# Sinkhorn normalisation of a router: log-sum-exp rounds against rounds of matrix scaling by matmul and reciprocal

**Profile.** How to read it: one execution, slowest core, us unless ns; L and a number is a source line. 1 busy time by engine, 2 the same in 40 slices (tenths; PEclk the granted TensorE clock), 3 DMA queues, 4 the chain that set the end, 5 groups by cost and what they waited for, 6 DMA issues and landing times. The chain is left out here.

```text
span 455.9 us, 7655 instructions; the slowest of 8 cores (450.5 to 455.9 us)
## 1 busy us (share of the span) xinstructions
PE 339.3 (74%) x2790; PEld 266.0 (58%) x2790; DVE 261.3 (57%) x547; ACT 209.6 (46%) x490; POOL 166.5 (37%) x114
## 2 busy tenths in 40 slices
PE   1477779827718999999999348897165855789996
PEld 0233456714417888888888225565024643689996
DVE  3344554267793154453431488974656764889863
ACT  2135655034533565665643123665226751555631
POOL 2003246132510166566530275643433130346520
PEclk9987755655956999999999756998569885889999
DMA  6999200049800259999600191400041304044000
GB/s 187 298 325 296 85 1 0 1 115 285 308 0 2 93 173 284 300 304 316 197 2 2 34 290 50 140 1 1 1 139 34 107 0 138 1 140 139 1 1 22
DMA packets 36004, 54.89 MB, mean 120 GB/s; under 512 B 2548, under 2 KB 26624, under 8 KB 35840
## 3 DMA queue, kind: packets, MB, share of 16 engines
q1 hardware_dynamic: 35440, 54.16, 38.6%
q10 hardware_dynamic: 528, 0.24, 0.3%
HBM read 54.17 MB, written 0.23 MB: 119 GB/s over the span
## 5 line engine op out<-in xcount | busy, mean ns | idle before, releaser
L710 POOL TENSOR_TENSOR w_first<-w_staged,w_first 128x1024 f16<-128x1024 f32 x32 | 67.6, 2128 | 100.3 <-ACT w_first L701 100.3
L1598 POOL TENSOR_TENSOR m_split<-m_staged,m_split 128x1024 f16<-128x1024 f32 x24 | 50.9, 2124 | 54.3 <-ACT m_split L1591 54.3
L1207 PE MATMUL ex_yb<-w_second,ex_h 128*128 128x256 f32 x256 | 59.2, 384 | 0.3 <-DVE ex_yf L1101 0.3
L1207 PEld LDWEIGHTS ex_yb<-w_second,ex_h 128*128 128x128 f32 x256 | 47.4, 190 | 6.3 <-issue 0.5
L1195 PE MATMUL ex_hid<-ex_xT,w_first 128*128 128x128 f16 x768 | 48.0, 225 | 0.9 <-ACT ex_xT L1142 0.8
L1195 PEld LDWEIGHTS ex_hid<-ex_xT,w_first 128*128 128x128 f16 x768 | 45.4, 101 | 3.6 <-issue 3.4
L1152 ACT ACTIVATE ex_h<-ex_hid,b 128x128 f32<-128x128 f32 x128 | 36.5, 368 | 20.1 <-PE ex_hid L1195 20.1
L1101 DVE TENSOR_TENSOR ex_yf<-ex_yb,b 128x256 f32<-128x256 f32 x16 | 6.8, 425 | 56.5 <-PE ex_yb L1207 56.5
L1106 DVE SCALAR_TENSOR_TENSOR ex_y<-ex_yf,ex_slot_gate,ex_y 128x256 f16<-128x256 f32 x16 | 28.6, 1785 | 9.3 <-ACT ex_y L1166 9.3
L2128 PE MATMUL ex_z<-hT,m_split 128*128 128x224 f16 x192 | 25.4, 272 | 4.1 <-DVE ex_p L2054 4.1
L1591 ACT ACTIVATE m_split<-m_staged 128x1024 f16<-128x1024 f32 x24 | 24.8, 1047 | 6.7 <-PEq L101 3.6
(11 more groups left out here) (363 smaller groups left out, 744.1 us busy)
## 6 DMA issues: line engine op xcount, KB each, us to landing
w_staged<-in_w SPq DMA_DIRECT2D x16, 1024.0 KB, 8.4
w_second<-in_w SPq DMA_DIRECT2D x16, 1024.0 KB, 10.5
m_staged<-in_m_w SPq DMA_DIRECT2D x24, 512.0 KB, 6.4
b<-in_b SPq DMA_DIRECT2D x1, 2048.0 KB, 12.5
xa_wl<-in_w0l SPq DMA_DIRECT2D x1, 768.0 KB, 10.4
rows<-in_rows SPq DMA_DIRECT2D x1, 608.5 KB, 9.5
route_wkv<-in_w1kv SPq DMA_DIRECT2D x1, 576.0 KB, 5.6
xa_ctx<-in_ctx SPq DMA_DIRECT2D x2, 281.2 KB
```

Of the source, the lines that this page charges most:

```text
L710: eng.tensor_tensor(core.w_first[:, e % RING, 1, at], core.w_staged[:, e % STAGES, at], core.w_first[:, e % RING, 0, at], ALU.subtract).th ...
L1207: last = pe.matmul(yb[0:SLOTS, 0:D], h[:, e % 2, f, :], core.w_second[:, e % RING, f * D:(f + 1) * D], start=(f == 0), stop=(f == FC - 1))
L1598: eng.tensor_tensor(core.m_split[e][:, 1, n, :], core.m_staged[:, e % M_STAGED, n, :], core.m_split[e][:, 0, n, :], ALU.subtract).then_inc ...
```

**Starting point.**

| what | value |
|---|---|
| time, median of 3 | 458.38 us |
| the profiled execution's own time | 457.71 us |
| its span (slowest core, core 6; cores 450.5 to 455.9) | 455.9 us |
| busy PE / DVE / ACT / POOL | 74% / 57% / 46% / 37% |
| granted TensorE clock 106 to 129 us, mean | 0.80 |
| granted TensorE clock 129 to 138 us | 0.50 |
| granted TensorE clock 140 to 144 us, 144 to 145, 145 to 160 us | 0.50, 0.77, 1.00 |
| PE busy 146 to 160 us / 160 to 240 us | 13.92 of 14 / 80 of 80 us |

**Task.**

```python
def _sinkhorn(logits, n_iters=6, tau=1.0):        # logits: (b, e, n)
    t = logits / tau
    for _ in range(n_iters):
        t = t - logsumexp(t, axis=-2, keepdims=True)   # over the experts
        t = t - logsumexp(t, axis=-1, keepdims=True)   # over the tokens
    return exp(t)

gate_logits = einsum('bnd,ed->ben', x, gate_query)
affinity = _sinkhorn(gate_logits / exp(log_temp))
gates, idx = top_k(affinity, CAP)                 # CAP = 64 of the tokens
expert_in = take_along_axis(x[:, None, :, :], idx[..., None], axis=2)
h = gelu(einsum('becd,edf->becf', expert_in, w1) + b1[None, :, None, :])
expert_out = einsum('becf,efd->becd', h, w2) + b2[None, :, None, :]
out = zeros_like(x).at[..., idx].add(gates[..., None] * expert_out)
```

**Patch.** The first round stays in logarithms, on tokens x experts (112 x 32) instead of 32 x 128, and ends as a matrix `kernelT` (32 x 112, exponentials against the row's maximum), which TensorE transposes into `kernel`. Rounds two to six each take two float32 matmuls of two columns and two reciprocals (v = 1 / (kernelT' u), u = 1 / (kernel' v), with a large constant that puts u of the other batch element to zero). The affinity is kernel times v, transposed, times u. The gate queries are loaded once instead of once for each batch element into a zeroed tile. The events of the context have new places: on PE the four `cT` stand ahead of the first transpose of the rounds, a `k` behind each of rounds 3 to 6 of the reference (i = 2 to 5), and the other ten behind the rounds and ahead of the transposes of `place`; ACT makes `wh` and all events behind its last work for the rounds; on DVE four `cT` and two `k` stand in the rounds, four events in the top-k, and eight behind it.

```diff
@@ -289,18 +290,15 @@
                   .then_inc(mask_in, 16)
                 sp.dma_start(core.rows[:, 4:NROWS], inp["rows"][:, 4:NROWS].broadcast_to([128, NROWS - 4])).then_inc(rows_in, 16)
                 sp.dma_start(wo[:], inp["w0o"].rearrange("(c p) n -> p c n", p=128)).then_inc(wo_in, 16)
-                sp.wait_ge(zeroed, 2)
-                for b in range(B):
-
-                    sp.dma_start(core.gate_query[:, :, b, b * E0:(b + 1) * E0],
-                                 inp["gate_query"].rearrange("(c p) n -> p c n", p=128)).then_inc(gate_query_in, 16)
+                sp.dma_start(core.gate_query[:], inp["gate_query"].rearrange("(c p) n -> p c n", p=128))\
+                  .then_inc(gate_query_in, 16)
                 for e in range(STAGES):
                     load_first(core, sp, e)
                 for e in range(RING):
                     load_second(core, sp, e)
                 for e in range(STAGES, RING):
                     load_first(core, sp, e)
-                sp.wait_ge(gate_query_in, 16 * B)
+                sp.wait_ge(gate_query_in, 16)
 
             @block.gpsimd
             def _(pool):
...
@@ -719,12 +716,15 @@
 
 
 
-ACT_PAUSE = {n + 1: event for n, event in enumerate(CTX_EVENTS) if n + 1 < 3 * SINKHORN}
-DVE_PAUSE = {n + (2 if event[0] == "cT" else 3): event for n, event in ACT_PAUSE.items()}
-ACT_LAST = CTX_EVENTS[len(ACT_PAUSE):]
-DVE_LEFT = [event for n, event in DVE_PAUSE.items() if n >= 3 * SINKHORN] + ACT_LAST
-DVE_BEFORE_TOP = [event for event in DVE_LEFT if event[0] == "v"][:1]
-DVE_LAST = [event for event in DVE_LEFT if event not in DVE_BEFORE_TOP]
+CTX_WITH_FIRST = [event for event in CTX_EVENTS if event[0] == "cT"]
+CTX_BEHIND = {2: ("k", 0, 0), 3: ("k", 0, 1), 4: ("k", 0, 2), 5: ("k", 0, 3)}
+CTX_LATE = [event for event in CTX_EVENTS if event not in CTX_WITH_FIRST and event not in CTX_BEHIND.values()]
+
+DVE_AFTER_V = {1: ("cT", 0, 0), 2: ("cT", 1, 0)}
+DVE_AFTER_U = {1: ("cT", 0, 1), 2: ("cT", 1, 1), 4: ("k", 0, 0), 5: ("k", 0, 1)}
+DVE_LEFT = [event for event in CTX_EVENTS if event not in DVE_AFTER_V.values() and event not in DVE_AFTER_U.values()]
+DVE_AFTER_TOP = {2 * n: event for n, event in enumerate(DVE_LEFT[:4])}
+DVE_LAST = DVE_LEFT[4:]
 FRONT_BANKS = 5
 VW = HD1 + 1
 DIAGONAL = 128 + PAD
...
@@ -882,10 +880,21 @@
         ones = st.sb("ones", [BE, S])
         logits = st.bank("logits")
         xTb, placeb = st.bank("xTb"), st.bank("placeb")
...
+        tTb, affTb, upb = xTb[0:BE, 0:S], placeb[0:BE, 4 * BE:4 * BE + S], xTb[0:BE, S:S + B]
+        vpb, kernelb = logits[0:S, BE:BE + B], placeb[0:S, 2 * BE:3 * BE]
+        others = core.col("others", 0, B, parts=BE)
...
+        def by_batch(a):
+
+            return a.rearrange("p (b e) -> p b e", e=E0)
+
         with nc.Block() as block:
 
             @block.sync
...
@@ -930,50 +935,51 @@
                 dve.wait_ge(hi_ready, 1)
                 dve.tensor_tensor(core.norm_lo[:], xn[:], core.norm_hi[:], ALU.subtract)
                 dve.wait_ge(logits_written, 1)
-                dve.wait_ge(tscale, 1)
-                step(dve.tensor_scalar(rows[:, 0:S], logits[0:BE, 0:S], invt[:], None, ALU.mult))
-
-                def pause(n):
-                    if n in DVE_PAUSE:
-                        prep.dve(dve, DVE_PAUSE[n])
-
-                by3 = by_expert[:].rearrange("p (k e) -> p k e", e=E0)
-                for i in range(SINKHORN):
-
-                    step(dve.transpose(by_expert[:], rows[:]))
-                    step(dve.tensor_reduce(m[:], by3, AX.X, ALU.max))
-                    dve.tensor_tensor(by3, by3, widen(m[:], 2, E0), ALU.subtract).then_inc(t_ready, 1)
-                    pause(3 * i)
-                    dve.wait_ge(e_ready, i + 1)
-                    dve.tensor_reduce(s[:], e[:].rearrange("p (k e) -> p k e", e=E0), AX.X, ALU.add).then_inc(s_ready, 1)
-                    pause(3 * i + 1)
-                    dve.wait_ge(l_ready, i + 1)
-                    step(dve.tensor_tensor(by3, by3, widen(ln[:], 2, E0), ALU.subtract))
-
-                    step(dve.transpose(rows[:], by_expert[:]))
-                    dve.tensor_reduce(um[:], rows[:, 0:S], AX.X, ALU.max, negate=True).then_inc(u_ready, 1)
-                    pause(3 * i + 2)
-                    dve.wait_ge(ul_ready, i + 1)
-                    last = dve.tensor_scalar(rows[:, 0:S], rows[:, 0:S], um[:], ul[:], ALU.add, ALU.subtract)
-                    if i < SINKHORN - 1:
-                        step(last)
-                    else:
-                        last.then_inc(u_ready, 1)
-
-
-                for event in DVE_BEFORE_TOP:
-                    prep.dve(dve, event)
-                dve.wait_ge(aff_ready, 1)
-
-                step(dve.tensor_copy(left[:], aff[:]))
+                first = by_batch(logits[0:S, 0:BE])
+                step(dve.tensor_reduce(m[:], first, AX.X, ALU.max))
+                dve.tensor_tensor(by_batch(d[:]), first, widen(m[:], 2, E0), ALU.subtract).then_inc(d_ready, 1)
+                dve.wait_ge(e_ready, 1)
+                dve.tensor_reduce(s[:], by_batch(e[:]), AX.X, ALU.add).then_inc(s_ready, 1)
+                dve.wait_ge(l_ready, 1)
+                dve.scalar_tensor_tensor(out=by_batch(t[:]), in0=by_batch(d[:]), scalar=invt[:], in1=widen(ln[:], 2, E0),
+                                         op0=ALU.mult, op1=ALU.subtract).then_inc(t_ready, 1)
+                dve.wait_ge(tT_written, 1)
+                dve.tensor_reduce(um[:], tTb, AX.X, ALU.max, negate=True).then_inc(um_ready, 1)
+                dve.wait_ge(kernelT_ready, 1)
+                step(dve.tensor_scalar(first_u[:], others, us[:], None, ALU.add))
+                dve.reciprocal(u[:], first_u[:]).then_inc(u_ready, 1)
+                for i in range(1, SINKHORN):
+
+                    dve.wait_ge(vp_written, i)
+                    dve.reciprocal(v[:], vpb).then_inc(v_ready, 1)
+                    if i in DVE_AFTER_V:
+                        prep.dve(dve, DVE_AFTER_V[i])
+                    if i == SINKHORN - 1:
+                        dve.wait_ge(v_ready, i)
+                        dve.wait_ge(kernel_ready, 1)
+                        dve.tensor_tensor(by_batch(scaled[:]), by_batch(kernel[:]), widen(v[:], 2, E0), ALU.mult)\
+                           .then_inc(scaled_ready, 1)
+
+                    dve.wait_ge(up_written, i)
+                    dve.reciprocal(u[:], upb).then_inc(u_ready, 1)
+                    if i in DVE_AFTER_U:
+                        prep.dve(dve, DVE_AFTER_U[i])
+
+                dve.wait_ge(u_ready, SINKHORN)
+                step(dve.tensor_reduce(u1[:], u[:], AX.X, ALU.add))
+                dve.wait_ge(affT_written, 1)
+                step(dve.tensor_scalar(aff[:], affTb, u1[:], None, ALU.mult))
                 for r in range(CAP // 8):
-                    step(dve.max(best[:], left[:]))
-                    step(dve.match_replace(left[:], best[:], left[:], -1.0))
+                    of = left if r else aff
+                    step(dve.max(best[:], of[:]))
+                    step(dve.match_replace(left[:], best[:], of[:], -1.0))
+                    if r in DVE_AFTER_TOP:
+                        prep.dve(dve, DVE_AFTER_TOP[r])
                 step(dve.tensor_scalar(taken[:], left[:], 0.0, None, ALU.is_lt))
                 step(dve.tensor_tensor_scan(order[:], ones[:], taken[:], 0.0, ALU.mult, ALU.add))
                 step(dve.tensor_tensor(order[:], order[:], taken[:], ALU.mult))
-                dve.tensor_scalar(order[:], order[:], -1.0, None, ALU.add).then_inc(aff_ready, 1)
-                dve.tensor_tensor(taken[:], aff[:], taken[:], ALU.mult).then_inc(aff_ready, 1)
+                dve.tensor_scalar(order[:], order[:], -1.0, None, ALU.add).then_inc(order_ready, 1)
+                dve.tensor_tensor(taken[:], aff[:], taken[:], ALU.mult).then_inc(order_ready, 1)
                 for event in DVE_LAST:
                     prep.dve(dve, event)
                 dve.wait_ge(place_written, 2)
@@ -983,29 +989,22 @@
             @block.scalar
             def _(act):
                 act.preload_act_table_set("natural_log_exp_and_others")
-                act.activation(invt[:], core.row("log_temp", parts=BE), ACT.Exp, scale=-1.0).then_inc(tscale, 1)
+                act.activation(invt[:], core.row("log_temp"), ACT.Exp, scale=-1.0).then_inc(tscale, 1)
                 for b in range(B):
                     act.wait_ge(xT_written, B)
                     act.activation(xT[:, b, :], xTb[:, b * DC * S:(b + 1) * DC * S], ACT.Copy).then_inc(xT_ready, 1)
+                act.wait_ge(tscale, 1)
+                act.wait_ge(d_ready, 1)
+                act.activation(e[:], d[:], ACT.Exp, scale=invt[:]).then_inc(e_ready, 1)
+                act.wait_ge(s_ready, 1)
+                act.activation(ln[:], s[:], ACT.Ln).then_inc(l_ready, 1)
+                act.wait_ge(um_ready, 1)
```

(83 more changed lines are left out.)

**Forecast.** The prediction took the routing chain up to `place` to bound the experts' start: 458.4 us less 1 us for an earlier `place` and 1.5 us for the clock gives 455.9 us, range 451.5 to 460.0 us.

**Outcome.** Slower: a run takes 0.56% more time than it did.

The changed kernel took 460.69 us, median of 20 runs, against 458.39 us of the kernel before in the same runs: 1.0056 times the time before, 95% interval 1.0032 to 1.0080. It is slower by some 2.5 us. The two profiled executions are alike in kind: 458.4 us for the slowest core after, 455.9 us before.

What follows compares the result with a forecast made beforehand.

Steps and rivals of the forecast that it cites:

- The stage sets when the experts start: Routing stage: experts start only when `place` is ready at 136.98 us, so the chain of rounds, top-k and context events counts.
- The rounds end 5 us earlier: Routing rounds: 30.3 us before; with context landing at 104.09 us and `k` between rounds, they end at about 124 us.
- The late `wh`: ACT and POOL in the rounds: `wh` behind the matrix, then 3.08 us of `wl`; first `k` starts at about 113.5 us.
- Most of it is given back behind the rounds: Top-k and behind it: ten context events still to do, `place` at about 136 us, leaving a gain of 1 us.
- The wait of the last `v` for a bank that DVE frees late: End of the context work: the last `v` waits for banks that DVE frees only behind the top-k; no separate size.
- The experts' first matmuls partly at the full clock: Experts' first 48 matmuls: 5.26 us at half clock, 2.84 us at full; may run partly at full clock, 1.5 us gained.
- a way to the other side: Blocked `k` and ten-event tail last 2 to 3 us longer, clock falls before experts: 460.5 us; slower by over 0.2%: chance 0.22.

**Why the prediction was wrong.**

The prediction was 455.9 us, a gain of 2.5 us; the kernel takes 460.7 us, 1.0056 times the time before. The main cause of the measured outcome is the context work (keys `k` and values `v` for the second cross attention, in pieces called events) that was moved behind the rounds. With the ten events behind the rounds left out, and the other events and the rounds as changed, the time was 454.3 us, and the span averaged over the eight cores and over executions (the mean core, below) fell by 6.1 us (455.3 to 449.2). From the first maximum of the top-k to `place`, the tail, it takes 7.7 us before, 13.7 us after, and 8.0 us with the ten left out: the tail takes back the 5.3 us that the rounds gained. Core 6 is the slowest core of the profiled execution, and the prediction was worked out on the rows of that core.

- The stage sets when the experts start. Held: leaving the ten events out shortened the stretch from the router's logits to the experts' first matmul by about 6 us and the mean core by 6.1 us.
- The rounds end 5 us earlier, about 25.3 us after the logits are read. Held: 24.6 us on core 6, 24.9 us on the mean core, 30.2 before. The reasons held too: the context lands 5.3 us after the logits, its transposes hold PE until the first transpose of the rounds, and each `k` between rounds costs 1.9 us. A round of the new kind alone takes 1.37 us (its matmuls at 108.73, 110.11 and 111.47 us on one core of a kernel without a `k` between them), for which 1.4 had been estimated. The late `wh`, the float16 weights that ACT now makes behind the matrix, was counted as well; with `wh` made earlier again the rounds took 22.5 us and the mean core fell by 2.5 us, to 0.5 us under the kernel before.
- Most of it is given back behind the rounds. Right in kind, and this is the main step that failed, a term that was mis-sized: 12 us were counted from the first maximum to `place`, and 13.7 us were measured on the mean core, 14.8 us on core 6. (The prediction speaks of ten events there and places twelve on DVE; twelve is right, since two `k` from between the rounds had still to pass DVE.) The wait of the last `v` for a bank that DVE frees late was foreseen. What it did to the clock was not: PE stood idle for 2.2 us on core 6, the granted clock fell to 0.50, and the last three `v` took 1.28 us each, not 0.65, 1.9 us in all; the cores on which it fell have a tail 1.0 to 2.1 us longer than those on which it did not. And the five operations that number the tokens ran beside POOL's work on the last `k` and took 2.4 us, not the 1.35 us of before (127.12 to 129.56, against 134.53 to 135.88). With the ten events left out they take 1.3 us again. The fallen clock is not what makes the tail long, though: with one event behind each of the eight maxima it stayed at 1.00 on every core until `place`, and the tail was 13.6 us all the same.
- The experts' first matmuls partly at the full clock, 1.5 us. This step failed: the first 48 matmuls take 4.73 and 4.80 us on the mean core in two profiles, 5.09 and 4.94 us before, a gain of 0.1 to 0.4 us. On core 6 they take 5.28 us, with the clock at 0.50 from before `place`. On three cores (3, 5 and 7) the clock was still at 1.00 when they began, as the prediction had hoped, but it fell during them, and they took 4.47 us.
- Not foreseen at all, and so put at nothing: the table load of ACT, 1.28 us. It stood behind the last context event before too, but there it was over at 130.55 us, inside the top-k. Now it ends the stage on the cores with the slow `v` and adds 0.6 us there (2.95 us from `place` to the first hidden matmul, 2.36 before). With the load moved to an idle place of ACT it was 2.35 us on the mean core, with the tail as it was. The mean core's span fell by 1.2 us in that run, of which these rows explain 0.4 us.

The stretch from logits to experts is 1.1 us longer than before on the mean core, the mean core's whole span 1.9 us. The rest is open. It does not lie behind the stretch: from there to the end the mean core takes 316.3 and 316.8 us in two profiles after, 316.3 and 317.5 us in two before. In the profiles it lies ahead of the logits, which are read at 97.1 and 97.7 us after, at 96.7 and 95.5 us before. The first stage may end later because of the changed load of the gate queries; with the old load put back the mean span was lower by 0.6 us, which is within the scatter, and the time of the slowest core did not fall (1.0064 of before).

The prediction named a way to the other side, with 460.5 us: blocked `k` and a tail that last 2 to 3 us longer than summed, with the clock low before the experts. The number is close to the 460.7 us measured, partly by luck. The tail was longer, by 1.7 us on the mean core, and the clock gave back little; but the blocked `k` cost no more than summed, since the rounds ended 0.4 us earlier than forecast, and some of the time came from the table load and from ahead of the stage. A chance of 0.22 for a slower kernel was small for two conditions that hang together on most cores: the wait for a bank in the tail is also idle time of PE, ahead of which the clock stood at 1.00 and behind which it stood at 0.50.

**What to carry to other kernels.**

Work that hides in the waits of a chain is not free to move: when the chain gets shorter, price the hidden work as if the chain were gone, because it can become the next bound. Here 5.3 us were gained in the rounds and 6.0 us lost behind them, and of the orders that were tried the one with all `k` behind the rounds brought the most, 1.8 us from the logits to the experts. Look at the last operation of every engine before a barrier too: one that ended early before, as the table load did, can end the stage as soon as its predecessor comes late.

**What the hardware showed.**

DVE operations took longer beside POOL's and ended just behind them. In the kernel before, one 32 x 128 subtraction of DVE took 2.53 us, where the same line took 0.27 us without POOL; it starts after POOL's operation that makes `wl` (100.36 to 103.44 us) and ends 0.15 us behind it, at 103.59 us. The DVE timeline of the kernel before, in its first and second rounds:

```profile
101.06 2.53 DVE L951 TENSOR_TENSOR route_by_expert<-route_by_expert,route_ln 32x128 f32<-32x128 f32 x1 [0.27 <-ACT route_ln L996]
...
108.41 0.27 DVE L951 TENSOR_TENSOR route_by_expert<-route_by_expert,route_ln 32x128 f32<-32x128 f32 x1
```

After, the numbering of the tokens shows the same on core 6, where POOL works without a pause from 126.80 to 129.33 us: the scan ends at 128.27, an operation of POOL at 128.04; the product at 128.78, POOL's next at 128.67; the subtraction at 129.40, POOL's last at 129.33.

```profile
127.12 0.33 DVE L978 TENSOR_SCALAR route_taken<-route_left 32x112 f32<-32x112 f32 x1
127.49 0.78 DVE L979 TENSOR_TENSOR_SCAN route_order<-route_ones,route_taken 32x112 f32<-32x112 f32 x1
128.30 0.48 DVE L980 TENSOR_TENSOR route_order<-route_order,route_taken 32x112 f32<-32x112 f32 x1
128.82 0.58 DVE L981 TENSOR_SCALAR route_order<-route_order 32x112 f32<-32x112 f32 x1
129.31 0.25 DVE L982 TENSOR_TENSOR route_taken<-route_aff,route_taken 32x112 f32<-32x112 f32 x1
```

The Trainium skill, "SBUF — State Buffer", section "Who interferes with whom", states that a DVE instruction with two inputs in SBUF contends with a GpSimd instruction that reads SBUF, and that the one that comes second waits until the other is through. The trace agrees: the 32 x 128 subtraction, the scan and the product each read two inputs in SBUF, and each ends 0.11 to 0.23 us behind an operation of POOL. The subtraction of 0.58 us reads one such input and was held up as well (0.21 us in the kernel before).

ACT's table load took 1.28 us before and after, and the stage's barrier let DVE go 0.30 us after its end (135.78 to 136.08 us on core 6 of the changed kernel). The Trainium skill, "ScalarE: Activation LUTs", section "What ACT_TABLE_LOAD costs", gives about 1283 ns for the load, with which this agrees, and a drain of about 1380 ns more, of which nothing is seen here: DVE waits only for the barrier.

A clock that rises early can end lower. In the changed kernel the full clock came on core 6 at 2.6 us behind the first maximum of the top-k, PE ran ahead of DVE and stood idle for 2.2 us, and the clock fell to 0.50. On core 5 it came 5.6 us behind the first maximum, PE waited 0.45 us, and the clock stayed at 1.00. From the first maximum to `place` core 6 took 14.8 us and core 5 13.0 us. The idle time alone does not decide it: in the kernel with all `k` behind the rounds PE stood idle for 1.8 to 2.1 us ahead of its last `v` on four cores, and the clock stayed at 1.00 there.
